# A Mamba and mixture-of-experts kernel: silu, |x| and relu issued in earlier slots, and unread matmuls added on TensorE

### Which function is being tuned?

```python
def _mamba(x, ...):                                   # D_INNER 128, 16 states, 512 tokens per batch
    xin, z = jnp.split(einsum('btd,ed->bte', x, in_proj_w), 2, axis=-1)
    xc = silu(sum(xp[:, k:k + T, :] * conv_w[:, k] for k in range(8)) + conv_b)
    dbl = einsum('btd,ed->bte', xc, x_proj_w)         # dt (8), Bmat (16), Cmat (16)
    delta = softplus(einsum('btr,dr->btd', dt, dt_proj_w) + dt_proj_b)
    dA = exp(delta[..., None] * -exp(A_log))
    dBx = delta[..., None] * Bmat[:, :, None, :] * xc[..., None]
    # scan over t: h = h * dA_t + dBx_t ; y_t = sum_n h * C_t
    y = (y + xc * D_param) * silu(z)
    return einsum('btd,ed->bte', y, out_proj_w)

def _L0_attn_ref(x, ...):
    x = x + _mamba(layernorm(x) * g1 + b1, ...)
    h = relu(einsum('btd,hd->bth', layernorm(x) * g2 + b2, w1) + b1)
    return x + einsum('bth,dh->btd', h, w2) + b2

def _L0_ffn_ref(x, ...):                              # 8 experts, the best two weighted
    h = silu(einsum('td,edf->etf', flat, w1))
    y = einsum('etf,efd->etd', h, w2)
    return einsum('etd,te->td', y, cw)

x = x + _L0_attn_ref(layernorm(x), ...)               # x: 8 batches x 512 tokens x 128
x = x + _L0_ffn_ref(layernorm(x), ...)
```

### What does the change do?

In rounds that scan, ScalarE does conv's silu in slot 1, ahead of the copy of x3T, and |x| and relu at the end of slot 2. TensorE does delta's product at the end of slot 1. In the lead round, which scans nothing, these keep their slots. TensorE also gets matmuls of 128x128 by 128x512 whose results nobody reads: 8 in the lead round's slot 14; 3 in each of the slots 2 to 15 of the first two scanning rounds, behind the sum of states; and 5 at the start of slot 2 in each round that scans and has an expert unit. The 20 that the lead round had in slot 8 write another bank.

```diff
--- before.py
+++ after.py
@@ -19,6 +19,7 @@
 PAIRS = NE // 2
 WARM = 20
 PE_SUMMED = 2
+FILL_LEAD, FILL_FIRST, FILL_ROUND = 8, 3, 5
 EPS_LN, EPS_TOP = 1e-5, 1e-9
 EPS_PAIR = EPS_LN * EPS_LN / (1.0 + EPS_LN)
 PAIR_GAIN = (1.0 + EPS_LN) ** -0.5
@@ -334,6 +335,7 @@
                      ("h1", (8,), MIDDLE, 1, hid_done, HF, 2), ("h2", (9,), MIDDLE, 1, hid_done, HF, 3),
                      ("h3", (10,), MIDDLE, 1, hid_done, HF, 4), ("ffn", FFN_AT, MIDDLE, 1, res_done, 1, 1),
                      ("t1", (12,), NORMS, 0, xnfull_done, 1, 1), ("conv", CONV_AT, NORMS, 0, xc_done, 1, 1)]
+            DELTA = [t[0] for t in turns].index("delta")
             assert [(t[0], t[3]) for t in turns if t[3] != BANK[t[0]]] == []
 
             def bank_of(st, k):
@@ -489,30 +491,49 @@
                     return {13: (NS, NS + 1, NS + 2), 15: (NS + 3,)}.get(n, ())
                 return () if i == LEAD + 1 and n < 2 else (n + 2,)
 
+            def keep_busy(bank, count):
+
+                for k in range(count):
+                    nc.tensor.matmul(bank[:, :], convw[0][:, 0, :], convw[1][:, 0:4, :], start=True, stop=True)
+
             def body(i):
                 st = stages(i)
                 if i == 1:
                     pe.wait_ge(wb_loaded, 16 * BACK_LOADS)
                 for n in range(NS):
                     if i == LEAD and n == 8:
-                        for k in range(WARM):
-                            nc.tensor.matmul(pH[0][:, :], convw[0][:, 0, :], convw[1][:, 0:4, :], start=True, stop=True)
+                        keep_busy(pO, WARM)
+                    if i == LEAD and n == 14:
+                        keep_busy(pO, FILL_LEAD)
+                    if n == 2 and st[SCAN] is not None and st[EXPERT] is not None:
+                        if st[EXPERT] == 0:
+                            pe.wait_ge(ysum_done, 2)
+                        else:
+                            pe.wait_ge(silu_done, st[EXPERT] * NE * FE - 1)
+                        keep_busy(pH[0], FILL_ROUND)
                     for m in broadcasts_at(i, n):
                         b, m = state_at(st, m)
                         if b is not None:
                             broadcast_B(b, m)
                     sum_states(st, n)
+                    if st[SCAN] is not None and st[SCAN] < PE_SUMMED and n >= 2:
+                        keep_busy(pO, FILL_FIRST)
                     if st[SCAN] is None and n == 2:
                         experts(st, n)
                     for k, (name, slots, stage, *_) in enumerate(turns):
                         for part, slot in enumerate(slots):
                             b = st[stage] if slot < NS else st[stage + 1]
+                            if name == "delta" and st[SCAN] is not None:
+                                continue
                             if slot % NS == n and b is not None:
                                 if part == 0:
                                     wait_bank(i, k)
                                 product(st, name, b, part)
                     if not (st[SCAN] is None and n == 2):
                         experts(st, n)
+                    if n == 1 and st[SCAN] is not None and st[FRONT] is not None:
+                        wait_bank(i, DELTA)
+                        product(st, "delta", st[FRONT], 0)
 
             rounds(body)
 
@@ -584,6 +605,13 @@
                     act.wait_ge(xnhi_done, norms)
                     act.wait_ge(xnlo_done, norms)
                 normalise(1, norms, xn1, xu(norms))
+
+            def softplus_head(front):
+
+                bias = vec[:, V_DTB:V_DTB + 1]
+                act.wait_ge(delta_mm, front + 1)
+                nc.scalar.activation(wide(expd, front), wide(pG[BANK["delta"]], front), ACT.Abs, bias=bias)
+                nc.scalar.activation(wide(reld, front), wide(pG[BANK["delta"]], front), ACT.Relu, bias=bias).then_inc(delta_read, 1)
 
             def decays_and_silu(i, st, n):
                 if n != 3:
@@ -632,12 +660,7 @@
                             nc.scalar.activation(xnT[0][:, 0:KC - 1], xnT[0][:, at:at + KC - 1].bitcast(FP32), ACT.Copy).then_inc(halohi_done, 1)
                             act.wait_ge(halohi_done, sum(goes_on(k) for k in range(norms + 1)))
                         nc.scalar.activation(xnT[0][:, KC - 1:KC - 1 + length(norms)], wide(xn1, norms), ACT.Copy).then_inc(xnhi_done, 1)
-                    if expert is not None and n == 1:
-                        act.wait_ge(t3_mm, expert + 1)
-                        if expert >= 1:
-                            act.wait_ge(ehid_mm, expert * NE * FE)
-                        nc.scalar.activation(wide(x3T[0], expert), wide(pG[BANK["t3"]], expert), ACT.Copy).then_inc(x3hi_done, 1)
-                    if front is not None and n == 2:
+                    if front is not None and n == slot_in(st, 1, 2):
                         act.wait_ge(conv_mm, front + 1)
                         if front >= 2:
                             act.wait_ge(ysum_done, 2 * front - 3)
@@ -648,6 +671,11 @@
                                              bias=vec[:, V_CONVB:V_CONVB + 1]).then_inc(xc_done, 1)
                         if i == LEAD:
                             nc.scalar.activation(expA[:, :], vec[:, V_ALOG:V_ALOG + NS], ACT.Exp).then_inc(expA_done, 1)
+                    if expert is not None and n == 1:
+                        act.wait_ge(t3_mm, expert + 1)
+                        if expert >= 1:
+                            act.wait_ge(ehid_mm, expert * NE * FE)
+                        nc.scalar.activation(wide(x3T[0], expert), wide(pG[BANK["t3"]], expert), ACT.Copy).then_inc(x3hi_done, 1)
                     if front is not None and n == 6 and i != LEAD:
                         gate(st, front)
                     if front is not None and n == 7:
@@ -658,14 +686,8 @@
                         nc.scalar.activation(of(bc, front), pG[BANK["bc"]][0:BCP, 0:length(front)], ACT.Copy).then_inc(bchi_done, 1)
                     if n == 3:
                         decays_and_silu(i, st, n)
-                    if front is not None and n == 3:
-
-
-
-                        bias = vec[:, V_DTB:V_DTB + 1]
-                        act.wait_ge(delta_mm, front + 1)
-                        nc.scalar.activation(wide(expd, front), wide(pG[BANK["delta"]], front), ACT.Abs, bias=bias)
-                        nc.scalar.activation(wide(reld, front), wide(pG[BANK["delta"]], front), ACT.Relu, bias=bias).then_inc(delta_read, 1)
+                    if front is not None and n == 3 and st[SCAN] is None:
+                        softplus_head(front)
                     if middle is not None and n == 6:
                         act.wait_ge(t2_mm, middle + 1)
                         nc.scalar.activation(wide(x2T, middle), wide(pG[BANK["t2"]], middle), ACT.Identity, scale=vec[:, V_G2:V_G2 + 1],
@@ -692,6 +714,8 @@
                         decays_and_silu(i, st, n)
                     if n != 14:
                         weigh_even(st, n)
+                    if front is not None and n == 2 and st[SCAN] is not None:
+                        softplus_head(front)
                     if norms is not None and n == 10 and st[SCAN] is not None:
                         normalise_input(norms)
                     if middle is not None and 7 <= n < 7 + HF:
```

### Where does the old version spend its time?

The page is one execution under the profiler, slowest core; times in us unless marked ns, Lnnn a source line. Parts: engine busy times, 40 slices in busy tenths (PEclk is TensorE's granted clock), DMA queues, the critical chain, the costliest instruction groups (busy, mean ns, idle before and its releaser), DMA issues.

```text
span 513.5 us, 8093 instructions
## 1 busy us (share of the span) xinstructions
PE 443.1 (86%) x2549; PEld 339.3 (66%) x2549; DVE 403.3 (79%) x827; ACT 410.3 (80%) x787; POOL 362.1 (71%) x405
## 2 busy tenths in 40 slices
PE   0769688699799979998899889978998998999996
PEld 0545244346568866886578667966797687888885
DVE  2456897697998899989997999899989759866331
ACT  2499778487999879986999699869896978876673
POOL 3456886968699489966797599769976865765121
PEclk9999989899999999998999999999999999999999
DMA  7643232044036321735056506650543253050000
GB/s 235 208 173 159 110 138 82 4 163 164 2 70 179 142 105 29 196 114 179 4 163 165 184 2 165 167 185 3 133 114 103 34 127 107 26 81 1 22 11 10
DMA packets 20235, 54.69 MB, mean 107 GB/s; under 512 B 1985, under 2 KB 13809, under 8 KB 15073
## 3 DMA queue, kind: packets, MB, share of 16 engines
q1 hardware_dynamic: 16640, 41.60, 22.4%
q0 software_dynamic: 3552, 12.58, 12.5%
HBM read 39.24 MB, written 2.36 MB: 81 GB/s over the span
## 4 chain that ended last, share of the span: by engine, by line
PE 46%; ACT 23%; DVE 17%; issue 8%; POOL 4%; SPq 1%; DMA 1%; POOLq 0%; DVEq 0%; ACTq 0%
PE pO L476 13%; PE pH L466 10%; ACT dA L547 6%; PE pG L401 6%; PE pG L422 5%; PE pG L430 4%; DVE hs L865 3%; ACT hm L599 2%; PE pH L444 2%; DVE pBC L753 2%; ACT L547 2%; PE pBC L433 2%; ACT xn L554 2%; POOL hC L993 2%; ACT L680 2%
## 5 line engine op out<-in xcount | busy, mean ns | idle before, releaser
L993 POOL TENSOR_TENSOR hC<-hs,hC 128x512 f32<-128x512 f32 (+1 forms) x144 | 172.6, 1216 | 51.7 <-DVE hs L865 51.6
L865 DVE TENSOR_TENSOR_SCAN hs<-dA,pBC 128x512 f32<-128x512 f32 (+1 forms) x128 | 146.2, 1142 | 0.3
L476 PEld LDWEIGHTS pO<-m2w,hm 128*128 128x128 f32 x1024 | 122.2, 192 | 12.9 <-issue 11.2
L476 PE MATMUL pO<-m2w,hm 128*128 128x128 f32 x1024 | 127.3, 276 | 2.1 <-ACT ym L567 1.5
L466 PE MATMUL pH<-x3T,m1wp 128*128 128x512 f32 (+1 forms) x432 | 112.2, 395 | 10.1 <-ACT hm L599 10.1
L753 DVE TENSOR_TENSOR pBC<-u,pBC 128x512 f32<-128x512 f32 (+1 forms) x144 | 90.1, 627 | 29.3 <-PE pBC L433 29.1
L599 ACT ACTIVATE hm<-pH 128x512 f32<-128x512 f32 (+1 forms) x144 | 72.5, 548 | 29.7 <-PE pH L466 28.4
L466 PEld LDWEIGHTS pH<-x3T,m1wp 128*128 128x128 f32 x432 | 73.9, 191 | 29.6 <-ACT hm L599 12.6
L547 ACT ACTIVATE dA<-delta,negA 128x512 f32<-128x512 f32 (+1 forms) x144 | 84.5, 667 | 0.2
L433 PE MATMUL pBC<-bc,sel 96*128 96x512 bf16 (+1 forms) x144 | 52.7, 368 | 21.9 <-DVE hs L865 20.3
L973 POOL TENSOR_TENSOR xs<-xs,ym 128x512 f32<-128x512 f32 (+1 forms) x36 | 44.6, 1239 | 29.3 <-DVE ym L837 29.3
(11 more groups left out here) (109 smaller groups left out, 643.6 us busy)
## 6 DMA issues: line engine op xcount, KB each, us to landing
hC<-crows SPq DMA_DIRECT2D x28, 1024.0 KB, 4.6
hC<-hC POOLq DMA_DIRECT2D x10, 1024.0 KB, 6.9
hC<-crows SPq DMA_DIRECT2D x8, 512.0 KB, 3.8
hC<-hC POOLq DMA_DIRECT2D x4, 512.0 KB, 5.2
out<-xs SPq DMA_DIRECT2D x7, 256.0 KB, 5.3
hid<-in_moe_w SPq DMA_DIRECT2D x1, 1024.0 KB, 6.3
m2w<-in_moe_w SPq DMA_DIRECT2D x1, 1024.0 KB, 6.8
xs<-in_x SPq DMA_DIRECT2D x2, 256.0 KB, 3.2
```

Source lines behind the costliest of these rows:

```text
L476: last = nc.tensor.matmul(tok(pO, j), hm[:, (e % 2) * FE + f, j * P:(j + 1) * P], m2w[:, e, f, :], start=(f == 0), stop=(f == FE - 1))
L865: nc.vector.tensor_tensor_scan(hs[:, n % R_H, 0:length(scan)], dA[:, n, 0:length(scan)], wide(B_bank(scan, n), scan), carry[:, n:n + 1] if ...
L993: nc.gpsimd.tensor_tensor(hC[:, n, 0:length(scan)], hs[:, n % R_H, 0:length(scan)], hC[:, n, 0:length(scan)], ALU.mult).then_inc(hC_done, 1)
```

### How fast was the old version?

| what | value |
|---|---|
| time, median of 3 runs | 513.17 us (512.84 to 515.12) |
| the profiled execution's own time / its span | 515.29 us / 513.5 us |
| PE (TensorE matmul) busy | 443.1 us (86%) |
| ACT (ScalarE) busy | 410.3 us (80%) |
| DVE (VectorE) busy | 403.3 us (79%) |
| POOL (GpSimd) busy | 362.1 us (71%) |
| chain that ended last | PE 46%, ACT 23%, DVE 17%, issue 8%, POOL 4% |
| mean granted TensorE clock | 0.985 of full speed |

### Faster or slower?

Run time went up by 1.6%.

The change took 523.28 us (median; 522.79 to 523.75) beside 514.14 us for the kernel before: ratio 1.0162, 95% interval 1.0118 to 1.0206. It is about 9 us slower, where 508.7 us was forecast and the range ended at 514.5 us.

The account below looks back on a forecast made before the run. The prediction took ScalarE to bound the first third of steady rounds. Steady rounds -4.5 us, clock -2 us and first-round fillers +2 us summed to -4.5 us, giving 508.7 us, between 502.5 and 514.5.

Parts of the forecast that it names:

- charged 2 us: First two scanning rounds: three fillers in each of 14 slots, 20 us of work, mostly hidden by scans, cost 2 us.
- the 0.7 us that they were counted as: First two scanning rounds: three fillers in a slot were taken as 0.7 us of TensorE work.
- The prediction's own sentence on how it might end slower: First rounds: fillers stand ahead of needed products, their 20 us find half that slack; chance of slower 0.13.
- the 519 us given: End time if first-round fillers find only half their slack and each steady round takes 1 us more.
- 0.75 us each, 4.5 us in all: Six steady rounds: 1.15 us gained less about 0.4 us charged, about 0.75 us each, 4.5 us together.
- The reading of the chain: Steady round: first expert's hidden products, silu, six decays, |x| and relu, next silu; moving |x| and relu saves 1.15 us.
- the z product's 0.87 us wait: Steady round: the z product waits 0.87 us for |x| and relu, which the change moves earlier.
- the reading that ScalarE binds the first third of the round: Steady round of about 52 us: ScalarE bounds the first third, though TensorE and VectorE are nearly full.
- 1.15 us: Steady round: |x| and relu, 0.57 + 0.58 us behind the decays, leave the chain for ScalarE's 2.70 us wait.
- The clock was to give back 2 us: 235 to 290 and 96 to 120 us: about 1.6 us lost in each; fillers win back perhaps 2 us in all.
- charged 0.3 to 0.5 us each round: Steady rounds: delta's product and filler, 2.2 us, overfill TensorE's 1.66 us gap, delaying the out product 0.3 to 0.5 us.

### Why was the prediction wrong?

The main cause of the slowdown is work and waits added to TensorE's fixed order in the first two scanning rounds. Two parts were measured by undoing them. Without the 84 unread matmuls (fillers) of those two rounds the kernel took 515.53 us instead of 523.28, 7.75 us less. With delta's product, conv's silu, |x| and relu moved up only from the third scanning round it took 518.2 us, 5.1 us less. With both undone it took 511.59 us, 11.7 us less, and 0.8% faster than the kernel before (515.18 us beside it, against 514.14 us beside the change, so that the differences from 523.28 us are good to about 1 us).

**The fillers of the first two rounds were charged 2 us; they cost 6.6 to 7.75 us.** (6.6 us is the same step without the early product, 518.2 to 511.59.) The prediction argued from an average: TensorE busy 21.33 of 24 us from 96 to 120 us, and scans binding most of the rest. The stretch is not even. From 112.48 to 121.16 us TensorE was busy 8.68 of 8.68 us at full clock, and there every filler stood in front of products that the round needed: with ten of them in it, the stretch took 2.70 us more, 0.55 to 0.68 us for the three of a slot, nearly the 0.7 us that they were counted as. So their size was right, and in that stretch the slack was not there. The last 1.6 us of their cost came in the third round, where the change was granted 0.94 and the kernel without these fillers 1.00. The prediction's own sentence on how it might end slower, with the fillers finding only half their slack, named this; the page's averages did not refute it, and a busy row of the last slots alone would have raised its chance from 0.13. Its terms also come to more than the 519 us given: 10 us in place of 2 makes 508.7 into 516.7 us, and 1 us more in each of six rounds into 522.7 us.

**Delta's product in the first two rounds was not priced at all; it cost 3.9 to 5.1 us** (515.53 to 511.59, and 523.28 to 518.2, with all four moves undone in those rounds). The prediction read one steady round and carried it to all. In a steady round conv's silu is done before TensorE comes to delta's product, because expert products stand ahead of it. The first two rounds have no expert unit. There TensorE reached the product 2.88 us before its input, stood still with the B broadcast of the fifth state behind it, and VectorE waited 6.63 us for that broadcast; in the second round TensorE waited 0.73 us for conv's silu.

**The wait also took the clock down.** After those 2.88 us without a product, the clock granted from 45.6 to 49.6 us was 0.57, so mostly the lower level, 1.2 GHz, and delta's product took 1.66 us instead of 1.02. The Trainium skill, TensorE: Matmul & The Clock Gate, What's actually happening, says that the throttled state is the default and that activity releases it; the trace agrees (0.57 after the wait, 1.00 from 50 to 55 us).

**The steady rounds were to give 0.75 us each, 4.5 us in all; they gave about 1.1 us, and the last round took 1.2 us back.** From the first scan of unit 3 to that of unit 8 the rounds were 0.1, 0.5, 0.0 and 0.5 us shorter than before in units 3, 5, 6 and 7 (unit 4 is told with the clock); up to the fourth scan of unit 8 the change then lost 1.2 us. The reading of the chain was right as far as it went: the z product's 0.87 us wait is gone. ScalarE's silu of the next expert came at 310.59 us against 303.57 us before, where the round as a whole ran 8.3 us late: 1.28 us gained. But VectorE's scan of the seventh state came at 312.16 us against 303.88 us, 8.28 us late like everything on VectorE. It had been working without a gap on scans, norm statistics and the expert choice, and TensorE then waited for that scan. In the chain of waits of the kernel after, the same stretch runs over VectorE alone:

```profile
307.29 0.69 DVE pBC L777
307.98 1.12 DVE hs L889
309.10 0.47 DVE pdif L835
...
309.60 0.44 DVE pdif L838
...
310.24 0.34 DVE rank L841
...
311.57 0.12 DVE pBC L777
...
312.16 1.21 DVE hs L889
```

The test is to leave out 1.36 us of VectorE's work per unit in slot 5 (the comparison and ranking of expert probabilities). The kernel before gained 0.2% by it, down to 513.9 us. The kernel with the four moves only from the third scanning round, and without fillers in the first two, gained 0.6%, down to 507.23 us. The round of unit 3, at full clock in all four, took 53.04 us before and 53.07 us with VectorE relieved there, since the broadcast behind the z product (0.38 us) and the experts' out products (0.79 us) then held VectorE up; it took 52.92 us with the moves and 52.19 us with both. So the freed time exists and appears only once VectorE is relieved.

The step that failed here is the reading that ScalarE binds the first third of the round while VectorE is merely nearly full: in these slots both chains were level, and taking 1.15 us off one left the other. The Trainium skill, Perfetto Trace Analysis, Identifying the Most-Contended Engine, ranks engines by occupancy, and TensorE, since matmuls are pipelined, by its share of peak FLOPs and the busy share of its weight loads. By occupancy and weight loads VectorE is first in a steady round, 48.31 us of 51.32 beside 45.45 of ScalarE and 39.37 of weight loads. The runs agree with it in part: with the moves in place, relieving VectorE took 0.73 us off the round of unit 3, but in the kernel before nothing.

**The clock was to give back 2 us; in the profile 2.6 us came back, and whether the fillers brought them is not shown.** In the execution before, TensorE ran at a granted 0.66 from 235 to 240 us, and the round that scans unit 4 took 55.58 us, against 52.93 us in the kernel after. That stretch ran at 1.00 in the kernel after, but also with the moves and no filler at all, which got the same 2.6 us, and in the kernel before with VectorE relieved (53.05 us). The dip moves about: with the moves and no filler it stood in the round of unit 7 (0.96), in the kernel before with VectorE relieved in those of units 5 to 7 (0.97, 0.97, 0.96). All five kernels with five fillers a round were granted 1.00 from unit 3 to the end of the scans, and none of the three kernels without them was; that is one execution each, so it speaks for the fillers and does not prove it. In the first two rounds the fillers raised the clock from 0.98 to 1.00 (44 to 130 us, with the moves only from the third round), and the kernel was slower by 6.6 us.

**The fillers of the steady rounds were charged 0.3 to 0.5 us each round.** In most of them they cost nothing that shows: with the four moves in all rounds and no fillers in the first two, the rounds of units 3 and 4 took 52.93 and 52.95 us with five fillers a round and 52.95 and 52.94 us with none. They did cost in the first and the last round in which they stand, those of units 2 and 8: with them and the lead round's eight the kernel took 515.53 us, with none at all 513.78 us.

### What carries over to other kernels?

An operation moved up in an in-order queue is only as early as its latest input, and it holds all that stands behind it; check the rounds in which the pipeline is filling or draining, not one steady round, before a move is carried to all. Filler work counts at full price wherever its engine has no gap, so place it by the gap and not by the slot, and judge it by time: with fillers in the first two rounds the clock rose from 0.90 to 0.98 there and the kernel was 7.75 us slower. Before counting a gain on a chain, look for the other engine that works through the same stretch without idle time; that engine's finish is the most the gain can reach.

### What did the runs show of the hardware that was not expected?

The mean granted clock said little of the time: 513.78 us at 0.971 (moves without fillers), and 518.2 us at 0.999 (all fillers, the four moves only from the third scanning round on). And TensorE fell to its lower clock after short waits in a busy kernel: in the kernel before, a wait of 1.67 us for a scan, which ended at 234.35 us, was followed by 5 us at a granted 0.66. Not every such wait does it: one of 1.66 us in the next round, which ended at 289.93 us, was followed by a granted 1.00 from 290 to 295 us.

```profile
228.00:235.00 7.00, 5.14 (x33) 4.00 (x31) 6.90 (x9) 4.39 (x12) 3.79 (x3) 1.00 0.59 217
235.00:240.00 5.00, 5.00 (x18) 3.59 (x19) 5.00 (x14) 1.52 (x3) 2.87 (x4) 0.66 0.50 170
```
